# Two-block graph network in fp32: batches written out, waits carried by instructions, helper steps of block 2 placed anew over two PSUM banks, normalisation in transposed form

## Chip, cores and metric

One core of one Trainium2 chip. The metric is the device time of one execution in microseconds (us). Shapes: 8 batches (B) of 1024 nodes (N) with 128 features (D), a 1024 x 1024 adjacency matrix, 4 heads in the second block.

## The reference

Both blocks work on each batch. All is fp32.

```python
h = relu(layernorm(x))
# block 1: graph attention with one head
h = h @ W + b_lin
scores = h @ h.T * adj;  scores = where(scores == 0, -1e16, scores)
x = x + softmax(scores) @ h + b
h = relu(layernorm(x))
# block 2: spectral step, then a transformer layer
L_norm = 2 * adj / lam_max - I                     # lam_max: largest eigenvalue
h2 = relu(layernorm(L_norm @ h @ Wc + bc, g1, be1));  x1 = h2 + h
q, k, v = x1 @ Wq, x1 @ Wk, x1 @ Wv                # 4 heads of 32
o = softmax(where(adj > 0, q @ k.T / sqrt(32), -1e9)) @ v
x2 = layernorm(x1 + o @ Wo + bo, g2, be2)
m = gelu(x2 @ W1 + b1) @ W2 + b2
x = x + layernorm(x2 + m, g3, be3)
```

## The kernel before

SBUF tiles have 128 partitions; a batch is 8 tiles of 128 nodes. PSUM has 8 banks of 512 fp32 columns (`banks`). The five engines each run their own list of instructions in order, and semaphores tie them together. TensorE is called PE here, VectorE DVE, ScalarE ACT, GpSimd POOL and SyncE SP.

**Block 1** (`block1`) runs over 8 batches, each in 8 units, one tile of rows each. A unit: PE makes the scores (L1081), DVE marks what is masked (L883), POOL scales the mark (L698), DVE adds it and takes the maximum (L889), ACT does exp with the row sum (L773), PE transposes (L1092), DVE and ACT copy the halves out (L904, L784), PE multiplies with the values (L1104). Beside it run the power iteration for the eigenvalue (L1051) and the next batch's preparation. The function `batches` writes batch 0 and batch 7 out and puts batches 1 to 6 into a Fori loop that has two batches in its body, so that it jumps back twice. The last batch and the tail `TAIL1` prepare batch 0 of block 2.

**Block 2** (`block2`) runs over 8 batches in 32 units each (8 tiles of rows times 4 heads), again with batches 1 to 6 in a Fori loop of two. The units are the backbone, in three stages that trail each other:

- PE makes the scores of two units at once (L1854, a pair; banks 0 to 3). It may start when DVE has read the pair before (`low_done`).
- DVE adds the mask and takes the minimum into `prob` (L1689, `low_unit`), which frees the scores' banks.
- ACT does exp one unit later (L1525).
- Two units later PE transposes the row in 8 pieces into banks 4 and 5 (L1865, `transpose_unit`), and needs both banks empty. The low half is copied to `pt` by DVE (L1698, `evac_lo`), or by ACT (L1535) for the units in `LO_BY_SCALAR`; the high half always by ACT (L1546, `evac_hi`).
- Each 8 units make a quarter. Its attention output is summed in bank 6 in two halves (L1880, `values_half`), at units 10 and 12 after the quarter's start (`AV_AT`), and copied to `oT` by ACT (L1555, `copy_out`).

**Helper steps** stand between these. In the same loop over the units, batch n+1 is prepared (names in `PREP2`) and batch n-1 is finished (`POST2`). One table, `BESIDE`, gives for each unit which steps come in its first half and in its second; all five engines walk the same table and each does its part of a step. Steps in `BANKED` fill a PSUM bank by PE and have it copied out by ACT or DVE, all on bank 7 (`aux`), counted by one pair of semaphores, `aux_ready` and `aux_free`: PE waits for the copy of the banked step before it. The steps, in the order of the data:

- preparation: `ln1_stats` (DVE), `ln1_relu` (ACT, L281), `h1t` (PE transposes, L377; ACT copies to `fT`, L286), `g` (times Wc, L384; ACT copies, L289), `gsplit` and `gmid` (split in three bf16 parts by DVE and POOL), `ag` (graph step, 4 tiles per half, L396; DVE, L353), `lng_*` (layer norm, DVE and POOL), `lng_relu` (DVE), `x1t` (L377, L286), `q`, `k` (L428; ACT), `v` (L384; ACT), `qstack` and `kstack` (DMAs that swap head pairs)
- finish: `or` (PE transposes `oT`, L377; DVE multiplies by 1/row sum, L1647), `ot` (PE transposes the result back, L377; ACT copies to `fT`, L1508), `wo` (times Wo, L384; DVE adds, L1652), `ln2_*`, `x2t` (L377, L1508), `w10` to `w13` (times W1, L1830; ACT adds the bias, L1514), `gelu` (ACT, L1520, with a table load before and after), `w20`, `w21` (times W2, L1838; DVE, L1667), `ln3_*`, and the store by SP (L1370)

Batch 7 has a shorter table, `BESIDE_LAST`, and the steps `FINAL_AT`, which finish batch 7 itself in three pieces; there the normalisation is already transposed: POOL spreads 1/row sum over columns (L1475), PE transposes it (L1914), DVE multiplies `oT` by it (L1742).

A wait goes through a function `hold` on DVE, POOL and SP, so that it sits on an instruction of its own:

```python
def hold(s, value):
    dve.wait_ge(s, value)
    dve.sem_inc(held_dve, 1)
```

Inside the loops the value waited for depends on the loop's register.

## Time and profile before

| | |
|---|---|
| median of 3 runs | 1356.7 us (1352.85 to 1357.03) |
| profiled execution | 1358.68 us, of which the span from first to last instruction 1356.9 us |
| PE busy | 1174.0 us (87%), 10222 matmuls |
| PE weight loads | 766.7 us (57%) |
| DVE busy | 893.9 us (66%) |
| ACT busy | 823.1 us (61%) |
| POOL busy | 399.9 us (29%) |
| DMA | 42.31 MB, 31 GB/s on average |
| chain that ended last | PE 40%, ACT 11%, DVE 8%, issue 6% of the span |

The busy times are those of the hardware profiler; a matmul's end is modelled, so that two that follow each other overlap by a little. In the timeline a row is a run of alike instructions: start in us from the span's start, busy us, engine, line, operation, what is written from what, count; in brackets the idle time of the engine before it and what ended it. "Issue" stands for idle time in which the engine waited for nothing that the profile shows.

### The profile page before, as it was taken

The page shows a single profiled execution, that of the slowest core. Times are in us where ns is not written, and L with a number is a line of the kernel's source. Part 1 is how long each engine was busy: PE and PEld are TensorE (multiplying, and loading weights), DVE is VectorE, ACT ScalarE, POOL GpSimd, SP SyncE. Part 2 cuts the span into 40 slices and gives each one's busy share as a digit, 9 for nine tenths or more (in the row PEclk, how much of TensorE's full clock was granted, in tenths as well). Part 3 has the DMA queues.
Part 4 walks back from the last instruction along what each step waited for, and adds up shares of the span by engine and source line. Part 5 has one row for each costly group of instructions (what it writes and reads, how often), then busy time and mean ns, then how long its engine had stood idle before and what let it go on. Part 6 is the DMA issues. An engine that isn't in the chain of part 4 may idle for free.

```text
span 1356.9 us, 28460 instructions
## 1 busy us (share of the span) xinstructions
PE 1174.0 (87%) x10222; PEld 766.7 (57%) x10222; DVE 893.9 (66%) x2105; ACT 823.1 (61%) x1465; POOL 399.9 (29%) x405
## 2 busy tenths in 40 slices
PE   4799999999995688898898889989978888998775
PEld 2455555555663465575575566656547556655544
DVE  4777667766743655666667667667656766767575
ACT  3444554455421657857847766875874786787653
POOL 3333333333420210232232324233223242422021
PEclk9799999999997899999999899999989999999887
DMA  6001101110102002002101200210210120021000
GB/s 194 16 1 32 32 0 31 31 31 0 32 17 55 16 2 71 1 2 55 48 2 38 67 2 14 63 28 2 71 34 1 32 71 2 17 55 33 16 16 16
DMA packets 64223, 42.31 MB, mean 31 GB/s; under 512 B 2272, under 2 KB 61024, under 8 KB 64096
## 3 DMA queue, kind: packets, MB, share of 16 engines
q1 hardware_dynamic: 64096, 40.64, 10.8%
q8 instruction: 77, 1.26, 0.4%
q14 instruction: 50, 0.41, 0.1%
HBM read 21.76 MB, written 12.58 MB: 25 GB/s over the span
## 4 chain that ended last, share of the span: by engine, by line
PE 40%; ACT 11%; DVE 8%; issue 6%; POOL 2%; DMA 0%; DVEq 0%; SPq 0%; ACTq 0%; POOLq 0%
PE banks L1865 10%; PE banks L1854 7%; PE banks L396 6%; PE banks L1880 5%; ACT prob L1525 4%; PE banks L384 3%; DVE prob L1689 3%; PE banks L1838 2%; PE banks L428 2%; PE banks L1830 2%; PE banks L377 2%; ACT h1x L281 1%; ACT pt L1546 1%; ACT pt L1535 1%; ACT hid L1520 1%
## 5 line engine op out<-in xcount | busy, mean ns | idle before, releaser
L1689 DVE CUSTOM_DVE_ANT_0 prob<-banks,off 128x1024 f32<-128x1024 f32 x256 | 310.1, 1217 | 184.7 <-PE banks L1854 181.8
L1525 ACT ACTIVATE prob<-prob,ntop 128x1024 f32<-128x1024 f32 x256 | 294.4, 1150 | 29.2 <-DVE ntop L1689 21.5
L1865 PE MATMUL banks<-ident,prob 128*128 128x128 f32 x2048 | 278.8, 280 | 34.7 <-ACT pt L1535 19.6
L1865 PEld LDWEIGHTS banks<-ident,prob 128*128 128x128 f32 x2048 | 230.2, 144 | 134.5 <-issue 100.1
L1546 ACT ACTIVATE pt<-banks 128x512 f32<-128x512 f32 x256 | 153.2, 599 | 94.8 <-PE banks L1865 92.8
L1854 PE MATMUL banks<-qk 32*128 32x512 f32 x512 | 149.0, 659 | 37.3 <-DVE ntop L1689 22.5
L1854 PE MATMUL banks<-kswap,qswap 32*128 32x512 f32 x512 | 149.0, 659 | 0.0
L773 ACT ACTIVATE prob<-banks,nmax 128x1024 f32<-128x1024 f32 x64 | 71.3, 1113 | 122.5 <-DVE nmax L895 122.4
L1081 PE MATMUL banks<-hT 128*128 128x512 f32 x256 | 129.3, 629 | 5.9 <-ACT prob L773 4.4
L1698 DVE COPY pt<-banks 128x512 f32<-128x512 f32 x164 | 112.3, 685 | 28.6 <-PE banks L1865 28.5
L1104 PE MATMUL banks<-pt,hrow 128*128 128x512 f32 x256 | 119.9, 593 | 0.7 <-DVE pt L904 0.7
L1880 PE MATMUL banks<-pt,vrow 128*32 128x256 f32 x1984 | 119.9, 382 | 0.0
L889 DVE CUSTOM_DVE_ANT_0 banks<-banks,z 128x1024 f32<-128x1024 f32 x64 | 78.9, 1232 | 52.7 <-POOL z L698 52.6
L698 POOL TENSOR_SCALAR z<-z 128x1024 bf16<-128x1024 bf16 x64 | 67.2, 1051 | 148.0 <-DVE z L883 144.4
L883 DVE SCALAR_TENSOR_TENSOR z<-banks,off 128x1024 bf16<-128x1024 f32 x64 | 77.9, 1218 | 27.7 <-PE banks L1081 26.3
L1535 ACT ACTIVATE pt<-banks 128x512 f32<-128x512 f32 x92 | 55.3, 601 | 66.7 <-PE banks L1865 66.6
L396 PEld LDWEIGHTS banks<-parts,adjT 128*128 128x128 fp8e4 x1536 | 86.5, 98 | 11.2 <-issue 11.1
L396 PE MATMUL banks<-parts,adjT 128*128 128x128 bf16 x1536 | 89.8, 219 | 1.4 <-DVE work L353 1.0
L1880 PEld LDWEIGHTS banks<-pt,vrow 128*32 128x32 f32 x1984 | 58.1, 109 | 42.2 <-issue 10.2
L1854 PEld LDWEIGHTS banks<-qk 32*128 32x128 f32 x512 | 39.3, 187 | 71.7 <-issue 36.3
L1092 PEld LDWEIGHTS banks<-ident,prob 128*128 128x128 f32 x512 | 60.7, 144 | 21.9 <-issue 20.4
L1081 PEld LDWEIGHTS banks<-hT 128*128 128x128 f32 x256 | 46.0, 195 | 46.1 <-issue 40.5
(189 smaller groups left out, 1726.5 us busy)
## 6 DMA issues: line engine op xcount, KB each, us to landing
xin<-in_x SPq DMA_DIRECT2D x8, 512.0 KB, 4.7
pt<-in_adj SPq DMA_DIRECT2D x8, 512.0 KB, 9.9
after_block<-xn SPq DMA_DIRECT2D x8, 512.0 KB, 3.5
h1x<-after_block SPq DMA_DIRECT2D x8, 512.0 KB, 4.0
x_of_two_batches<-h1x SPq DMA_DIRECT2D x8, 512.0 KB, 3.2
qswap<-qk SPq DMA_DIRECT2D x16, 256.0 KB, 3.4
hid<-x_of_two_batches SPq DMA_DIRECT2D x7, 512.0 KB, 5.7
hid<-after_block SPq DMA_DIRECT2D x7, 512.0 KB, 4.1
```

What stands on the lines that cost most here:

```text
L396: ins = nc.tensor.matmul(aux[:, P * q:P * (q + 1)], adjT[:, j, P * t:P * (t + 1)], gparts[part][:, j, :], start=(j == 0 and part == 0), st ...
L883: nc.vector.scalar_tensor_tensor(out=z[:, u % 2, :], in0=scores[u % 2], scalar=0.0, in1=off[:, u, :], op0=ALU.is_equal, op1=ALU.max).then_ ...
L889: nc.vector.tensor_tensor_reduce(scores[u % 2], scores[u % 2], z[:, u % 2, :], 1.0, -3.0e38, ALU.add, ALU.max, top[:, u:u + 1]).then_inc(t ...
L1081: ins = nc.tensor.matmul(scores[u % 2][:, HALF * k:HALF * (k + 1)], hT[:, par, P * u:P * (u + 1)], hT[:, par, HALF * k:HALF * (k + 1)], st ...
L1104: ins = nc.tensor.matmul(obank, hrow[:, par, j, :], pt[:, gpar, j, :], start=(j == 0), stop=(j == T - 1))
L1525: nc.scalar.activation(prob[:, u % SLOTS, :], prob[:, u % SLOTS, :], ACT.Exp, bias=ntop[:, u:u + 1], scale=-1.0, accum_out=den[:, par, u:u ...
L1546: nc.scalar.activation(pt[:, q % 2, HT:T, h, P * i:P * (i + 1)], banks[:, BANK_T + 1, :].rearrange("p (t n) -> p t n", t=HT), ACT.Copy)\
L1689: nc.vector.tensor_tensor_reduce(prob[:, u % SLOTS, :], scores[u % 2], off[:, u // H, :], 1.0, 3.0e38, ALU.add, ALU.min, ntop[:, u:u + 1]) ...
L1698: nc.vector.tensor_copy(pt[:, q % 2, 0:HT, h, P * i:P * (i + 1)], banks[:, BANK_T, :].rearrange("p (t n) -> p t n", t=HT)).then_inc(ptlo_d ...
L1854: ins = nc.tensor.matmul(banks[:, 2 * a + k, :], q, keys, start=True, stop=True, tile_position=(r, 0))
L1865: ins = nc.tensor.transpose(banks[:, BANK_T + half, P * q:P * (q + 1)], prob[:, u % SLOTS, P * t:P * (t + 1)], ident[:, :])
L1880: ins = nc.tensor.matmul(banks[HD * h:HD * (h + 1), BANK_O, 0:QN], vrow[:, par, j, HD * h:HD * (h + 1)], pt[:, q % 2, j, h, :], start=(j = ...
```

## The change

1. **Batches written out.** `batches` has no Fori loop any more in either block; all 8 batches are plain code, so every value waited for is a constant.
2. **Waits at instructions.** `hold` is a wait alone, without the increment of a semaphore of its own. The one pair `aux_ready`, `aux_free` of block 2 is replaced by a pair for each kind of step (`filled_...`, `freed_...`), and the w1 steps' copies raise theirs directly.
3. **Block 2, steps placed anew.** PE walks `BESIDE`, the other engines walk a table of their own, `ASIDE`. The copies of the transposed scores are dealt out anew: `LO_BY_SCALAR` has 15 units instead of 12, and the high halves of the 6 units in `HI_BY_VECTOR` are DVE's. In the pairs of `PAIRED` DVE masks both units ahead of its other work. Each of the 8 graph tiles is a step of its own.
4. **The O bank as second spare bank.** The steps in `ON_O` use bank 6, between two quarters of the attention output. `bank_order` walks the tables and gives each step the use of its bank that it must wait for.
5. **Transposed normalisation.** `or` and `ot` go. DVE makes 1/row sum and POOL spreads it over columns (`rden`), PE transposes that (`rt0`, `rt1`, 8 transposes), DVE multiplies `oT` by it into `fTq`, which `wo` reads. `x2t` and `w1` use `fTq` too.

```diff
 BESIDE = {
-    0: (["ln1_stats0"], []), 1: ([], ["ln1_stats1"]), 3: (["ln1_relu0"], ["ln1_relu1"]), 4: ([], ["h1t0"]),
-    5: (["h1t1"], ["x1b"]), 6: (["g0"], ["g1", "or0", "gsplit", "or1"]), 7: ([], ["ot0"]),
-    8: (["ot1"], ["wo0", "gmid"]), 10: (["wo1"], ["ln2_stats0", "ln2_stats1"]), 11: (["ag0a"], []),
-    12: (["ag0"], ["ln2_apply0"]), 13: ([], ["ag1a", "ln2_apply1", "ag1"]), 15: (["lng_stats0"], ["x2t0"]),
-    16: (["lng_stats1", "x2t1"], ["w10"]), 17: (["w11"], ["lng_apply0", "lng_apply1"]), 18: ([], ["w12"]),
-    19: (["w13"], ["lng_relu", "keep"]), 20: (["gelu"], []), 21: (["w20"], ["w21"]),
-    22: (["x1t0"], ["x1t1", "ln3_stats0"]), 23: (["q0"], ["q1", "qstack"]), 24: (["v0"], ["ln3_stats1", "v1"]),
-    25: (["k0"], ["k1", "kstack"]), 27: ([], ["ln3_apply0"]), 28: (["ln3_apply1"], []),
+    4: ([], ["h1t0"]), 5: ([], ["h1t1"]), 6: ([], ["g0", "g1", "rt0"]), 7: (["rt1"], []), 8: (["wo0"], []),
+    9: (["wo1"], []), 10: ([], ["ag0a", "ag0b", "ag0c"]), 11: (["ag0"], []), 13: ([], ["ag1a", "ag1b"]),
+    14: ([], ["ag1c", "x2t0"]), 15: (["ag1"], []), 16: (["x2t1"], ["w10"]), 17: ([], ["w11"]), 18: (["w12"], ["w13"]),
+    21: (["w20"], ["w21"]), 22: (["x1t0"], []), 23: (["x1t1", "q0"], []), 24: ([], ["v0"]), 25: (["q1"], ["v1"]),
+    26: (["k0", "k1"], []),
 }
+ASIDE = {
+    0: ([], ["ln1_stats0"]), 1: ([], ["ln1_stats1", "x1b"]), 3: (["ln1_relu0"], ["ln1_relu1"]),
+    5: ([], ["h1t0", "rden"]), 6: (["h1t1"], ["g0", "rt0", "g1"]), 7: (["rt1", "gsplit"], []), 8: (["wo0"], []),
+    9: (["gmid"], []), 10: (["wo1", "ln2_stats0"], ["ln2_stats1"]), 11: (["ln2_apply0", "ag0", "ln2_apply1"], []),
+    14: ([], ["lng_stats0"]), 15: (["x2t0"], ["ag1"]), 16: (["x2t1"], ["lng_stats1", "w10"]),
+    17: ([], ["w11", "lng_apply0"]), 18: (["lng_apply1"], ["w12"]), 19: (["w13"], ["gelu"]),
+    20: (["lng_relu"], ["keep"]), 21: (["w20"], ["w21"]), 22: (["x1t0"], []), 23: (["x1t1", "q0"], ["ln3_stats0"]),
+    24: (["ln3_stats1"], ["v0"]), 25: (["q1", "v1"], ["qstack"]), 26: (["k0", "k1"], ["kstack"]),
+    27: ([], ["ln3_apply0", "ln3_apply1"]),
+}
 ...
+ON_O = ('ag1', 'g1', 'h1t1', 'k1', 'v0', 'v1', 'w21', 'wo0', 'x1t1')
-LO_BY_SCALAR = (1, 9, 12, 14, 23, 25, 26, 27, 28, 29, 30, 31)
+LO_BY_SCALAR = (7, 9, 10, 11, 13, 14, 19, 22, 23, 25, 26, 28, 29, 30, 31)
+HI_BY_VECTOR = (3, 12, 17, 23, 28, 29)
+PAIRED = (0, 6, 7, 10, 13)
 ...
         def hold(s, value):
 
             nc.gpsimd.wait_ge(s, value)
-            nc.gpsimd.sem_inc(held_pool, 1)
 ...
         def batches(eng, body):
-            body(0, 0, 0)
-            with eng.Fori(0, (B - 2) // 2) as i:
-                for k in (1, 2):
-                    body(i * 2 + k, k % 2, None)
-            body(B - 1, (B - 1) % 2, B - 1)
+            for bt in range(B):
+                body(bt, bt % 2, bt)
 ...
+        def bank_order():
+
+            last, before = {}, {}
+            for bt in range(B):
+                table = tables(bt)[0]
+                for u in range(UNITS):
+                    for half in (0, 1):
+                        if half == 1:
+                            found = quarters(u, AV_AT[0])
+                            if found and (bt > 0 or not found[1]):
+                                q, ago = found
+                                g = (bt - ago) * (T // QT) + q
+                                before["O", g] = last.get(BANK_O)
+                                last[BANK_O] = (oT_done, g + 1)
+                        for s in table[u][half]:
+                            if s not in BANKED and s not in CONV:
+                                continue
+                            n = bt + 1 if s in PREP2 or s in CONV else bt - 1
+                            name = s[:3] + "a" if s in CONV else s
+                            whole = s[:3] if s in CONV else s
+                            if (name, n) not in before:
+                                before[name, n] = last.get(number(whole))
+                                last[number(whole)] = P2.freed(whole, n) if s in PREP2 else freed(whole, n)
+            before["end"] = last[BANK_AUX]
+            return before
 ...
+                if s == "rden":
+
+                    pool.wait_ge(rden_done, n + 1)
+                    if n > 0:
+                        pool.wait_ge(*filled("rt1", n - 1))
+                    nc.gpsimd.tensor_copy(rdx[:, :].rearrange("p (u d) -> p u d", d=HD), bc(rden[:, :], HD)).then_inc(rdx_done, 1)
 ...
-                    nc.scalar.activation(hidT[:, HALF * k:HALF * (k + 1)], bank, ACT.Identity, bias=b1_col[:, k // 2:k // 2 + 1])\
-                        .then_inc(hid_done, 1)
-                    act.wait_ge(hid_done, n * 4 + k + 1)
-                    act.sem_inc(aux_free, 1)
+                    nc.scalar.activation(hidT[:, HALF * k:HALF * (k + 1)], bank_of(s), ACT.Identity, bias=b1_col[:, k // 2:k // 2 + 1])\
+                        .then_inc(post_free["w1"], 1)
 ...
-                if s in ("or0", "or1"):
-                    dve.wait_ge(aux_ready, value)
-                    by_head = lambda a: a.rearrange("p (g d) -> p g d", d=HD)
-                    nc.vector.tensor_tensor(by_head(flat(post[:, tiles, :])), by_head(bank),
-                                            bc(rden[:, HT * H * k:HT * H * (k + 1)], HD), ALU.mult).then_inc(aux_free, 1)
+                if s in ("rt0", "rt1"):
+                    if k == 0:
+                        dve.wait_ge(oT_done, (n + 1) * (T // QT))
+                    dve.wait_ge(*filled(s, n))
+                    nc.vector.tensor_tensor(fTq[:, HALF * k:HALF * (k + 1)], bank_of(s), oT[:, HALF * k:HALF * (k + 1)], ALU.mult)\
+                        .then_inc(post_free["rt"], 1)
                 if s in ("wo0", "wo1"):
-                    dve.wait_ge(aux_ready, value)
+                    if k == 0:
+                        dve.wait_ge(out_done, n * 16 + 16)
+                    dve.wait_ge(*filled(s, n))
 ...
                 for u in range(UNITS):
-                    low_unit(bt, u)
+                    paired = u // 2 in PAIRED
+                    if u % 2 == 0 or not paired:
+                        low_unit(bt, u)
+                    if u % 2 == 0 and paired:
+                        low_unit(bt, u + 1)
                     aside(0, u)
```

In batch 7 the tables `BESIDE_LAST` and `ASIDE_LAST` keep the old places, with `rden` at unit 3 and `rt0`, `rt1` at 4 in place of `or` and `ot`, and `wo` at 6 and 7.

## Rows read from the trace of the kernel before

**Rows 1.** Windows: us, PE, PEld, DVE, ACT, POOL busy (count), PE clock, DMA share, GB/s

```profile
215.90:304.70 88.80, 87.19 (x575) 51.32 (x574) 63.10 (x141) 43.85 (x81) 30.57 (x48) 0.98 0.09 24
...
445.50:547.30 101.80, 84.00 (x818) 56.53 (x819) 61.29 (x133) 70.38 (x129) 15.63 (x12) 0.96 0.09 25
...
658.10:773.60 115.50, 100.62 (x971) 68.37 (x970) 75.89 (x186) 80.95 (x145) 36.22 (x25) 0.97 0.13 35
...
884.20:1000.40 116.20, 100.31 (x972) 68.10 (x970) 75.69 (x185) 80.87 (x144) 36.20 (x25) 0.97 0.13 35
...
1111.20:1221.80 110.60, 98.31 (x970) 66.96 (x969) 75.74 (x182) 80.49 (x144) 36.23 (x25) 1.00 0.10 28
1221.80:1326.10 104.30, 86.80 (x754) 56.14 (x757) 74.14 (x166) 70.14 (x121) 19.18 (x15) 0.93 0.07 20
```

**Rows 2.** Timeline of PE at a jump of block 2's loop and at its exit

```profile
990.42 1.07 PE L1865 MATMUL banks<-ident,prob 128*128 128x128 f32 x8 [1.04 <-ACT pt L1535]
996.05 1.22 PE L1854 MATMUL banks<-qk 32*128 32x512 f32 x2 [4.56 <-issue]
...
1217.44 1.07 PE L1865 MATMUL banks<-ident,prob 128*128 128x128 f32 x8 [1.04 <-ACT pt L1535]
1218.44 0.70 PE L1854 MATMUL banks<-qk 32*128 32x512 f32 x2
```

**Rows 3.** Timeline of PE at a jump of block 1's loop

```profile
253.18 0.60 PE L1039 MATMUL banks<-ident,hT 128*128 128x128 f32 x4
253.61 1.88 PE L1081 MATMUL banks<-hT 128*128 128x512 f32 x4
```

**Rows 4.** Waits of PE in one plain batch, 1111.2 to 1221.8: us in total, times, longest

```profile
PE banks L1865 <- ACT pt L1535: 4.1, 5, 1.0
PE banks L1854 <- DVE ntop L1689: 2.5, 3, 1.6
PE banks L1830 <- ACTq L1517: 1.6, 2, 0.8
PE banks L1838 <- ACT hid L1520: 1.2, 1, 1.2
PE banks L377 <- DVE post L1647: 0.8, 1, 0.8
PE banks L377 <- ACT fT L286: 0.8, 1, 0.8
PE banks L377 <- ACT work L289: 0.8, 1, 0.8
PE banks L428 <- ACT fT L286: 0.7, 1, 0.7
PE banks L428 <- ACT vrow L299: 0.7, 1, 0.7
```

**Rows 5.** Instructions by line, 1000.4 to 1111.2: count, busy us, mean ns, idle before

```profile
L1546 ACT ACTIVATE pt<-banks 128x512 f32<-128x512 f32 x33 | 19.7, 598 | 9.8 <-PE banks L1865 9.5
...
L1698 DVE COPY pt<-banks 128x512 f32<-128x512 f32 x20 | 13.7, 685 | 3.1 <-PE banks L1865 3.1
```

**Rows 6.** Timeline of PE, 4 transposes of ot1 and what follows

```profile
1134.94 0.66 PE L377 MATMUL banks<-ident,post 128*128 128x128 f32 x4
1135.43 1.04 PE L1865 MATMUL banks<-ident,prob 128*128 128x128 f32 x8
```

**Rows 7.** Instructions of L1475: duration in ns, least, median, most

```profile
L1475 POOL COPY work<-rden x3: 397/400/611, 1290.9 to 1330.7; 128x256 f32<-128x256 f32 x2, 128x512 f32<-128x512 f32 x1
```

**Rows 8.** Windows of the two ends of a plain batch, columns as in rows 1

```profile
1111.20:1143.00 31.80, 26.35 (x241) 18.15 (x239) 21.79 (x47) 24.36 (x47) 10.79 (x8) 1.00 0.05 15
...
1209.00:1221.80 12.80, 10.60 (x100) 6.33 (x99) 8.26 (x18) 11.56 (x23) 4.74 (x2) 1.00 0.19 53
```

**Rows 9.** Waits of PE in block 2's last batch, 1221.8 to 1326.1

```profile
PE banks L1865 <- DVE pt L1698: 9.1, 9, 3.9
```

**Rows 10.** Waits of PE in block 2's first batch, 445.5 to 547.3

```profile
PE banks L1854 <- DVE ntop L1689: 7.5, 5, 3.4
```

More of the change, by code:

```diff
@@ L99 @@
 BESIDE = {
[8 rows of a table removed]
-}
-POST2 = ("x1b", "or0", "or1", "ot0", "ot1", "wo0", "wo1", "ln2_stats0", "ln2_stats1", "ln2_apply0", "ln2_apply1", "x2t0", "x2t1",
-         "w10", "w11", "w12", "w13", "gelu", "w20", "w21", "ln3_stats0", "ln3_stats1", "ln3_apply0", "ln3_apply1")
-BANKED = ("h1t0", "h1t1", "g0", "g1", "ag0", "ag1", "x1t0", "x1t1", "q0", "q1", "k0", "k1", "v0", "v1",
-          "or0", "or1", "ot0", "ot1", "wo0", "wo1", "x2t0", "x2t1", "w10", "w11", "w12", "w13", "w20", "w21")
-PREP2 = [s for u in sorted(BESIDE) for half in BESIDE[u] for s in half if s not in POST2]
-BESIDE_LAST = {
[1 row of a table removed]
[5 rows of a table added]
+}
+ASIDE = {
[8 rows of a table added]
+}
+BESIDE_LAST = {
+    4: (["rt0"], ["rt1"]), 6: ([], ["wo0"]), 7: (["wo1"], []),
+    13: (["x2t0"], ["x2t1"]), 14: ([], ["w10", "w11"]), 15: (["w12"], ["w13"]), 17: (["w20"], ["w21"]),
+}
+ASIDE_LAST = {
[1 row of a table added]
     9: (["ln2_stats0"], ["ln2_stats1"]), 11: (["ln2_apply0"], ["ln2_apply1"]), 13: (["x2t0"], ["x2t1"]),
@@ L120 @@
 }
+ON_O = ('ag1', 'g1', 'h1t1', 'k1', 'v0', 'v1', 'w21', 'wo0', 'x1t1')
+AV_AT = (10, 12)
+LO_BY_SCALAR = (7, 9, 10, 11, 13, 14, 19, 22, 23, 25, 26, 28, 29, 30, 31)
+HI_BY_VECTOR = (3, 12, 17, 23, 28, 29)
+PAIRED = (0, 6, 7, 10, 13)
+COPY_AT = 12
+POST_KINDS = {"rt": 2, "wo": 2, "x2t": 2, "w1": 4, "w2": 2}
+PREP_KINDS = {"h1t": 2, "g": 2, "ag": 2, "x1t": 2, "q": 2, "k": 2, "v": 2}
+PREP2 = ("ln1_stats0", "ln1_stats1", "ln1_relu0", "ln1_relu1", "h1t0", "h1t1", "g0", "g1", "gsplit", "gmid", "ag0a", "ag0b", "ag0c",
+         "ag0", "ag1a", "ag1b", "ag1c", "ag1", "lng_stats0", "lng_stats1", "lng_apply0", "lng_apply1", "lng_relu", "keep",
+         "x1t0", "x1t1", "q0", "q1", "qstack", "v0", "v1", "k0", "k1", "kstack")
+BANKED = ("h1t0", "h1t1", "g0", "g1", "ag0", "ag1", "x1t0", "x1t1", "q0", "q1", "k0", "k1", "v0", "v1",
+          "rt0", "rt1", "wo0", "wo1", "x2t0", "x2t1", "w10", "w11", "w12", "w13", "w20", "w21")
+CONV = ("ag0a", "ag0b", "ag0c", "ag0", "ag1a", "ag1b", "ag1c", "ag1")
 UNITS = T * H
@@ L194, in prep_buffers @@
     res_done = sem("res_done")
+    ready = {kind: sem("filled_" + kind) for kind in PREP_KINDS}
+    free = {kind: sem("freed_" + kind) for kind in PREP_KINDS}
     return dict(zip(PREP_NAMES, (
@@ L1808, in _, with post_step @@
             pe.wait_ge(weights_in, 16 * NV)
[L1810 to L1812 removed]
+            before = bank_order()
+            needs = {"wo0": "rt0", "wo1": "rt1", "w10": "x2t0", "w11": "x2t1", "w12": "x2t0", "w13": "x2t1"}
+            def post_step(s, n):
                 k = int(s[-1])
[L1814 to L1816 removed]
+                bank = bank_of(s)
+                if before[s, n] is not None:
+                    pe.wait_ge(*before[s, n])
+                if s in needs:
+                    pe.wait_ge(*freed(needs[s], n))
+                if s in ("rt0", "rt1"):
                     if k == 0:
[L1818 to L1821 removed]
+                        pe.wait_ge(rdx_done, n + 1)
+                    for q in range(HT):
+                        t = HT * k + q
+                        ins = nc.tensor.transpose(bank[:, P * q:P * (q + 1)], rdx[:, P * t:P * (t + 1)], ident[:, :])
                 if s in ("wo0", "wo1"):
[L1823 removed]
+                    for q in range(HT):
+                        t = HT * k + q
+                        ins = nc.tensor.matmul(bank[:, P * q:P * (q + 1)], fTq[:, P * t:P * (t + 1)], wts["o"][:, :],
+                                               start=True, stop=True)
                 if s in ("x2t0", "x2t1"):
```

396 lines of the change are left out of this document (198 added, 198 removed), and 2 rows, old and new, of tables (ASIDE_LAST, BESIDE_LAST).

## The prediction

> **What bounds the kernel now.** I read the stages first, then the kernel's two loops, then the waits of PE inside one batch.
>
> The busy time by stage [rows 1] is cut at the first exp of a batch. Two batches of block 1 take 88.8 us with PE busy for 87.19: block 1 is bound by PE, and at most 1.6 us of it is idle. In block 2 the batches come in two lengths. Four of the six middle ones take 110.6 to 110.8 us (one stands there), the other two 115.5 and 116.2. The longer ones hold the end of a pass through the Fori loop of two batches. The first batch takes 101.8 us (no steps of a batch before it), the last 104.3 us. In a plain middle batch PE is busy for 98.3 us, ACT for 80.5, DVE for 75.7. So PE is nearest to its limit, 12.3 us short of it, and neither DVE nor ACT has more than 35 us to spare.
>
> Where a pass of block 2's loop ends [rows 2], PE starts 8 transposes at 990.42 and the next scores at 996.05, 5.63 us later; the idle time before them, 4.56 us, is called issue, so no work was waited for. At the exit of the same loop, where nothing jumps, the same two follow each other in 1.00 us (1217.44, 1218.44). The scores after the jump are also slower (2 of them in 1.22 us, not 0.70), as the granted clock of this batch averages 0.97 where plain ones have 1.00. In block 1, whose loop also jumps twice, the step ahead of such a jump (L1039) and the scores behind it (L1081) follow without idle time [rows 3]. What the jumps cost is thus block 2's alone.
>
> PE's waits in one plain batch [rows 4] fall into three kinds. **Bank waits**: PE wants bank 7 for the next helper step while ACT or DVE still copies the last one out. They are 1.6 (the w1 steps), 0.8, 0.8 and 0.8 (h1t1, or0, or1), 0.7 and 0.7 (q0, k0): 5.4 us. **Gelu**: 1.2 us before w20. **Rate waits**: 4.1 us for ACT's copies of the transposed scores, 2.5 us for DVE's masked row, which frees the scores' banks: 6.6 us, mostly at both ends of the batch, where no helper step fills PE. The sum, 13.2, is the idle time give or take the edges of the window.
>
> **The change, part by part.**
>
> Loops written out. The two jumps of block 2 go: 115.5 + 116.2 - 2 x 110.7 = 10.3 us [rows 1]. Block 1 gives nothing for its two [rows 3]. The register operations go as well; they ran beside busy engines and I cost them at nothing. The Trainium skill (Runtime: NRT & Kernel Launch, Instruction fetch mechanics) says that a taken jump to a target outside the two pages at hand makes the engine wait for a fetch, while a straight stream is fetched ahead. By that rule alone block 1's two jumps would cost like block 2's, and the sum would fall by 10 us more; the trace agrees in block 2 and not in block 1, and since [rows 3] leave no gap there that could go, this gets no chance of its own.
>
> Waits at instructions instead of at a semaphore increment of their own. What can be won outside block 2's batches is bounded by PE's idle time there, 1.6 us in two batches of block 1 [rows 1]: 0 to -6.4 us for eight. Most of these waits are met before the engine comes to them. I take -1.5, nearest to nothing.
>
> A second bank, and PE's steps on a table of their own. Bank 6 lies idle between two copies of the attention output; h1t1, g1, wo0, ag1, w21, x1t1, v0, v1 and k1 go there. Step by step: h1t0/h1t1 now differ in bank (0.8 gone). g0, g1, rt0: rt0 waits for g0's copy, which runs while PE does g1 (0.8 gone). x1t1 stands between x1t0 and q0 (0.7 gone), and scores and k0 stand between v1 and k1 (0.7 gone). The four w1 steps stay on bank 7. w10 and w11 are now parted by 8 transposes, and w12 follows after a pair of scores; but w13 comes straight behind transposes 16, whose copy ACT does ahead of w12's own. That copy and w12's take about 0.6 us each [rows 5], so a wait of up to 1.3 us comes back; I take 0.8. Net: -5.4 + 0.8 = -4.6 us (or1's wait goes with the next part; bounds -5.4 and -2).
>
> Normalisation in transposed form. or0, or1, ot0, ot1 were 16 transposes with two copies by DVE and two by ACT; rt0, rt1 are 8 transposes and two multiplications by DVE. PE saves 8 transposes, two groups of 4 at 0.49 each [rows 6]: -1.0 us. The two DVE operations stay (bank times an SBUF tile, as before). POOL gains a broadcast of 1024 columns; it took 400 ns for 256 columns and 611 for 512 [rows 7], so about 1.0 us, behind which only rt0 waits, with g0 and g1 on PE meanwhile: nothing. wo0 now waits for the store of the batch before last, which was issued at the batch's start, eight units earlier: nothing. x2t and w1 have their own tile fTq, so nothing waits there for the preparation's fT.
>
> Gelu one half unit earlier, w20 where it was. Between w13 and w20 PE has 8 transposes, scores, 8 transposes and an attention half, some 5 us, against a table load and gelu on ACT: -1.0 (bounds -1.2 and 0).
>
> Copies dealt out anew. DVE loses 3 low halves and gains 6 high ones, +3 x 0.685 = 2.1 us, so 77.8; ACT gains 3, loses 6 and the two copies of ot, -5 x 0.6 = -3.0, so 77.5 [rows 1, 5]. Of units 28 and 29, where ACT does exp and two copies per unit, it now does one. That, and pair 0 with both masks ahead of a copy, eases the rate waits of 6.6 us; two of the four units at the end keep ACT's two copies. I take -1.5 (bounds -4 and +2).
>
> What is late next: DVE. From unit 28 over the seam to the attention quarter at unit 10, which took 12.8 + 31.8 = 44.6 us, PE was busy for 37.0, ACT for 35.9 and DVE for 30.1 [rows 8]. By the new deal DVE gains five copies there (low halves of units 27 and 1, high halves of 3, 28 and 29), 3.4 us, and stands at 33.5; ACT loses the same five and the two of ot, and stands at 31.7; PE at 36.0. Three engines in lockstep, all over 31 of what I hope to be 41 us, won't leave PE without waits. I charge +1.5 us of new ones per batch (bounds 0 and +5, half of the 9.1 us that PE waits for DVE's copies in the last batch, where DVE is fullest [rows 9], and a little over).
>
> A middle batch: -4.6 - 1.0 - 1.0 - 1.5 + 1.5 = -6.6 us, 104.1 instead of 110.7. Six of them: -39.6.
>
> The first batch has the same kind of bank waits but for the batch before, and 7.5 us of waits for DVE's masked rows [rows 10], while DVE gets more copies: -3 (bounds -6 and +1). The last loses 1.0 of transposes and gets more copies for the same DVE: 0 (bounds -3 and +4).
>
> **Sum**: 1358.7 (the profiled execution; span 1356.9) - 10.3 - 39.6 - 3 - 0 - 1.5 = 1304.3 us. The median of the runs, 1356.7, is 2.0 below the profiled one, so 1302.
>
> **The rivals.**
>
> PE at its own pace. If the ready-made order hides nearly every wait, a middle batch comes down to PE's 98.3 - 1.0 us plus some 2: 99.3. Six times 4.8 more than forecast: about 1273. For it: the bank waits are a clean gap each. Against it: the rate waits are no matter of banks, and the account of [rows 8]. Chance 0.15.
>
> DVE and ACT take over. The gaps close on PE, but the copies and masks set the pace, and a middle batch stays between 106.5 and 110.7: 1317 to 1342, about 1332 with 109. For it: both engines end near 78 us busy in unequal stretches, and two of the waits that go stood in stretches where DVE was the releaser just after. The variant that the second bank isn't free when wanted belongs here: bank 6 must be copied out before each attention quarter at units 2, 10, 18 and 26 (wo0 by DVE ahead of 10, k1 by ACT at 26); late there, PE stops with the quarter. Chance 0.25.
>
> Slower: code fetching. Every batch now is code that is run once. If the straight stream had to wait for its fetch as after a jump, at 5.5 us each (115.5 and 116.2 against 110.7), then once per newly written batch, 12 times, would be +66: 1368. It decides from the tenth such stop on, against 54.4 us of gain. Against it: batch 0 into the loop, both second batches of a pass and the exit from the loop are straight code too, and show 1.00 us where the jump shows 5.63 [rows 2]. Chance 0.05, with milder forms that end near no change.
>
> That the waits don't merge into the instructions changes only the -1.5.
>
> **Numbers.** Forecast, 101.5 to 106.5 us a middle batch (1287 to 1317): 0.55. With the rivals at 0.15, 0.25 and 0.05 the time is 1302; the range 1277 to 1333 leaves out the lower half of the first rival, the upper third of the second, and the third. A measurement of this kernel can tell 0.3%, 4 us, from no change. Faster 0.94, same 0.02, slower 0.04.
>
> **What the changed profile would show.** Right: no idle time called issue of over 1 us on PE inside block 2, eight batches with no 115s among them, middle ones at about 104 with PE busy for 97; no wait of L377 or L428 steps for a copy; about 1 us before w13; DVE's and ACT's copies as what is left, around the seam of two batches. Block 1's batches as they were, 44 us each. Wrong: waits for DVE's copies of over 8 us per batch (second rival), waits called issue on PE in straight code (third), or waits of the attention's first half for the bank.

## The result, and the profile after

The changed kernel takes 1248.8 us (median of 4 runs, 1246.1 to 1252.1) against 1356.3 before: ratio 0.921, 95% interval 0.919 to 0.923. The forecast was 1302 us with a range of 1277 to 1333, so the kernel is 53 us faster than said and outside the range. The profiled execution took 1250.95 us.

Busy time by engine of the kernel after, from the page (share of the span, instructions):

```profile
span 1247.8 us, 25629 instructions
...
PE 1138.8 (91%) x10166; PEld 754.4 (60%) x10166; DVE 901.4 (72%) x2129; ACT 794.7 (64%) x1427; POOL 407.0 (33%) x412
```

The windows of the kernel after, cut at the first exp of a batch as in [rows 1], columns as there. They are two batches of block 1, the seam from block 1's last exp to block 2's first, then block 2's first batch, a middle one and the last:

```profile
205.40:290.30 84.90, 84.90 (x573) 50.91 (x572) 62.12 (x141) 44.27 (x80) 30.49 (x48) 1.00 0.09 26
376.60:423.90 47.30, 30.26 (x222) 19.36 (x220) 16.72 (x51) 8.26 (x14) 2.05 (x3) 0.85 0.19 50
423.90:516.60 92.70, 82.53 (x818) 56.30 (x819) 62.80 (x133) 67.36 (x126) 15.65 (x12) 0.97 0.11 27
1012.00:1111.10 99.10, 95.66 (x963) 66.18 (x962) 76.82 (x188) 76.56 (x140) 39.04 (x27) 1.00 0.11 31
1111.10:1218.00 106.90, 87.36 (x754) 56.16 (x756) 76.02 (x168) 67.51 (x117) 18.45 (x16) 0.92 0.05 16
```

The six middle batches now take 99.1 us each, with none of 115 among them. Beside 98.31 of 110.6 before [rows 1], PE is busy for 95.66 of 99.1. Block 1 stands at 84.90 of 84.90, busy all the time, at full clock.

PE's waits in that middle batch of the kernel after (us in total, times, longest); all of them, where before there were nine groups with 13.2 us [rows 4]:

```profile
PE banks L1948 <- ACT pt L1594: 1.4, 3, 0.7
PE banks L1948 <- DVE pt L1757: 0.9, 1, 0.9
PE banks L1901 <- DVE fTq L1704: 0.9, 1, 0.9
PE banks L1937 <- DVE ntop L1748: 0.4, 1, 0.4
```

L1948 are the transposes and L1937 the scores, so the rate waits are down to 2.7 us. Of the bank waits one is left, L1901: rt1 wants bank 7, which DVE's multiplication for rt0 still reads. No idle time called issue stands inside block 2.

Stage by stage, with the forecast's own terms (us; both profiled executions):

| stage | before | after | change | forecast |
|---|---|---|---|---|
| to block 1's last exp | 393.1 | 376.6 | -16.5 | -1.5 |
| seam | 52.4 | 47.3 | -5.1 | 0 |
| block 2, first batch | 101.8 | 92.7 | -9.1 | -3 |
| six middle batches | 674.5 | 594.5 | -80.0 | -49.9 |
| last batch | 104.3 | 106.9 | +2.6 | 0 |
| tail, and outside the span | 32.6 | 33.0 | +0.4 | 0 |
| profiled execution | 1358.7 | 1251.0 | -107.7 | -54.4 |

Thirty of the missing 53 us lie in the middle batches (5.0 each), fifteen in block 1, eleven in the seam and the first batch; the last batch and the tail give three back.

### The profile page after: what moved, and what is told of

The parts are those of the page before. It is cut to its first block, busy times and chain, and to the rows that moved or that the text cites. A ratio compares the mean times of both kernels' runs of the same rounds, so it can differ in the third digit from the quotient of the medians.

```text
span 1247.8 us, 25629 instructions
## 1 busy us (share of the span) xinstructions
PE 1138.8 (91%) x10166; PEld 754.4 (60%) x10166; DVE 901.4 (72%) x2129; ACT 794.7 (64%) x1427; POOL 407.0 (33%) x412
## 4 chain that ended last, share of the span: by engine, by line
PE 46%; DVE 12%; issue 3%; ACT 3%; POOL 2%; DMA 0%; SPq 0%; DVEq 0%; ACTq 0%; POOLq 0%
PE banks L1948 13%; PE banks L1937 9%; PE banks L1964 6%; PE banks L416 6%; DVE prob L1748 6%; PE banks L1921 2%; PE banks L444 2%; PE banks L408 2%; POOL rstd_next L271 2%; PE banks L401 1%; DVE stats_next L338 1%; DVE work L354 1%; ACT h1x L308 1%; PE banks L1905 1%; DVE pt L1757 1%
## 5 line engine op out<-in xcount | busy, mean ns | idle before, releaser
L1584 ACT ACTIVATE prob<-prob,ntop 128x1024 f32<-128x1024 f32 x256 | 294.0, 1148 | 44.7 <-DVE ntop L1748 44.7
L1948 PEld LDWEIGHTS banks<-ident,prob 128*128 128x128 f32 x2048 | 228.2, 143 | 144.6 <-issue 99.1
L1948 PE MATMUL banks<-ident,prob 128*128 128x128 f32 x2048 | 279.7, 280 | 26.3 <-DVE pt L1757 16.5
L1937 PE MATMUL banks<-qk 32*128 32x512 f32 x512 | 148.1, 655 | 15.4 <-DVE ntop L1748 8.5
L1605 ACT ACTIVATE pt<-banks 128x512 f32<-128x512 f32 x208 | 123.8, 595 | 48.9 <-PE banks L1948 48.9
L1937 PE MATMUL banks<-kswap,qswap 32*128 32x512 f32 x512 | 148.1, 655 | 0.0
L1111 PE MATMUL banks<-hT 128*128 128x512 f32 x256 | 126.2, 617 | 5.2 <-ACT prob L804 3.7
L1594 ACT ACTIVATE pt<-banks 128x512 f32<-128x512 f32 x116 | 68.9, 594 | 65.7 <-PE banks L1948 65.6
L1757 DVE COPY pt<-banks 128x512 f32<-128x512 f32 x140 | 95.9, 685 | 20.3 <-PE banks L1948 20.3
L1964 PEld LDWEIGHTS banks<-pt,vrow 128*32 128x32 f32 x1984 | 58.1, 109 | 42.2 <-issue 10.3
L268 POOL TENSOR_SCALAR ve_next<-mv_next 128x8 f32<-128x8 f32 x16 | 3.2, 198 | 234.0 <-DVE mv_next L347 234.0
L1122 PEld LDWEIGHTS banks<-ident,prob 128*128 128x128 f32 x512 | 59.7, 142 | 20.8 <-issue 19.1
## 6 DMA issues: line engine op xcount, KB each, us to landing
pt<-in_adj SPq DMA_DIRECT2D x8, 512.0 KB, 10.3
```

What stands on the lines that cost most here:

```text
L1111: ins = nc.tensor.matmul(scores[u % 2][:, HALF * k:HALF * (k + 1)], hT[:, par, P * u:P * (u + 1)], hT[:, par, HALF * k:HALF * (k + 1)], st ...
L1584: nc.scalar.activation(prob[:, u % SLOTS, :], prob[:, u % SLOTS, :], ACT.Exp, bias=ntop[:, u:u + 1], scale=-1.0, accum_out=den[:, par, u:u ...
L1605: nc.scalar.activation(pt[:, q % 2, HT:T, h, P * i:P * (i + 1)], banks[:, BANK_T + 1, :].rearrange("p (t n) -> p t n", t=HT), ACT.Copy)\
L1757: nc.vector.tensor_copy(pt[:, q % 2, 0:HT, h, P * i:P * (i + 1)], banks[:, BANK_T, :].rearrange("p (t n) -> p t n", t=HT)).then_inc(ptlo_d ...
L1937: ins = nc.tensor.matmul(banks[:, 2 * a + k, :], q, keys, start=True, stop=True, tile_position=(r, 0))
L1948: ins = nc.tensor.transpose(banks[:, BANK_T + half, P * q:P * (q + 1)], prob[:, u % SLOTS, P * t:P * (t + 1)], ident[:, :])
```

## What block 1 and the seam looked like before

These rows of the kernel before stand in none of [rows 1] to [rows 10]. First, PE's waits in the two batches of block 1 of [rows 1], then what follows such a wait behind `xn`, and three short windows, one in every second batch:

```profile
PE banks L1033 <- DVEq L915: 1.1, 1, 1.1
PE banks L1051 <- DVE xn L967: 0.5, 1, 0.5
```

```profile
95.67 1.76 PE L1051 MATMUL banks<-vp,qk 128*128 128x3 bf16 x64 [0.48 <-DVE xn L967]
97.30 2.60 PE L1081 MATMUL banks<-hT 128*128 128x512 f32 x4
```

```profile
98.50:101.90 3.40, 2.99 (x10) 1.59 (x9) 2.46 (x5) 1.64 (x3) 0.34 (x2) 0.50 0.00 0
187.20:190.60 3.40, 3.40 (x9) 1.43 (x8) 2.53 (x5) 1.65 (x4) 0.20 (x1) 0.50 0.00 0
276.00:279.40 3.40, 3.40 (x9) 1.46 (x8) 2.65 (x5) 1.58 (x3) 0.20 (x1) 0.50 0.00 0
```

The idle time is small, 1.6 us in two batches. But some 2.5 us after the wait of 0.5 us ends (at 95.67, 184.93 and 273.64), PE's granted clock stands at half, its lower level of 1.2 GHz, for 3.4 us, and PE counts as busy in it (3.40 of 3.40 in two of the three). By an estimate that is 1.7 us of work at full clock stretched to 3.4, and no column of idle time shows it. The column that does is the clock: 0.98 in [rows 1], 1.00 after.

DVEq L915 is the sequencer of DVE raising `aux_free` in the power iteration. Line L912 reduces the products; behind it stand a `hold` for that same result, with its increment, and only then the increment that PE waits for.

The seam, PE's timeline of the kernel before and of the kernel after, from the transposes of x1t to the k steps:

```profile
421.86 1.94 PE L377 MATMUL banks<-ident,h1x 128*128 128x128 f32 x8 [6.17 <-DVE h1x L368]
424.49 3.78 PE L428 MATMUL banks<-fT,w_q 128*128 128x512 f32 x4 [0.69 <-ACT fT L286]
428.95 3.78 PE L384 MATMUL banks<-w_v,fT 128*128 128x128 f32 x16 [0.69 <-ACT qk L293]
433.42 1.98 PE L428 MATMUL banks<-fT,w_k 128*128 128x512 f32 x4 [0.69 <-ACT vrow L299]
```

```profile
405.36 1.94 PE L401 MATMUL banks<-ident,h1x 128*128 128x128 f32 x8 [6.17 <-DVE h1x L392]
407.22 3.08 PE L444 MATMUL banks<-fT,w_q 128*128 128x512 f32 x4
410.14 2.01 PE L408 MATMUL banks<-w_v,fT 128*128 128x128 f32 x16
411.99 1.98 PE L444 MATMUL banks<-fT,w_k 128*128 128x512 f32 x4
```

From 421.86 to 433.42 it took 11.56 us, now 6.63. Three waits of 0.69 are gone, because each kind of step now has a semaphore pair of its own: before, one counter made q wait for the second copy of x1t though the bank it fills was free. The runs below bear this out: from block 1's last exp to block 2's first, the seam takes 52.3 to 54.2 us in all kernels with the one pair (before, u1, u2, u3) and 47.0 to 48.2 in all with a pair for each kind, also with one bank (a3, a7) and in the old places (b1). The clock rises sooner as well: the same 16 matmuls of v take 2.01 us, not 3.78.

## The experiments: block 1 and the waits

Kernels beginning with u and the one beginning with b are named by what they have; those beginning with a and c are the changed kernel with something taken back or added. "Middle" is the length of a middle batch of block 2.

**u1: the kernel before, with its batches written out and nothing else.**

```diff
-            with eng.Fori(0, (B - 2) // 2) as i:
-                for k in (1, 2):
-                    body(i * 2 + k, k % 2, None)
+            for bt in range(1, B - 1):
+                body(bt, bt % 2, None)
```

> The kernel before with the batches written out in both blocks and nothing else. Block 1 lost 16.5 us in the changed kernel, of which I had forecast 1.5. Theory: it was the increments after each wait, so here block 1 stays at 44 to 44.5 us a batch, block 2 loses the 10.3 us of its two jumps, and the time is about 1346. Rival: it was the register operations and waits on registers, which go here; then block 1 falls to about 42.4 us a batch and the time is about 1330 or less, with block 2's plain batches below 110.7 too.

Measured 1342.2 us, ratio 0.990 (0.988 to 0.992). All middle batches take 110.6 to 110.7 us, so block 2's jumps were worth 10.3 us as forecast. Block 1's last exp came at 385.6 instead of 393.1: 7.5 us that the forecast had at nothing, and between theory and rival. At most a small part of them are jumps. The six batches of the loop took 44.7, 44.5, 44.5, 44.2, 44.5 and 43.8 before, and each now takes 43.2 to 43.5. The second and the fourth, which end with a jump, gain 1.2 and 1.0 us, no more than the first, third and fifth; the sixth, which ends without one, gains 0.6. So both jumps together can hold about 1 us of the gain. The seam and block 2's first batch took 2.0 and 1.6 us more than before, so the whole fell by less than 17.8. The window of two of its batches in u1 shows the clock back at 1.00, and its waits show where the rest is:

```profile
211.30:297.70 86.40, 85.32 (x574) 50.74 (x573) 62.96 (x142) 43.62 (x80) 30.48 (x48) 1.00 0.09 25
```

```profile
PE banks L1031 <- DVEq L913: 1.1, 2, 0.5
```

With constants in place of register values the wait behind xn went, and the half clock is gone too. That this wait alone brings the half clock about wasn't tried: the waits of 0.54 to 1.0 us that u1 keeps, all for DVE's sequencer, are followed by none.

**u2: u1 without the increments behind the waits.**

```diff
             def hold(s, value):
 
                 dve.wait_ge(s, value)
-                dve.sem_inc(held_dve, 1)
```

> The same, and no increment after a wait any more; tables, banks and normalisation of block 2 as before. Theory: block 1 falls to 42.4 us a batch and the stretch between the blocks by some 5 us, about 1322; block 2's middle batches keep their bank waits and stay within 1.5 us of 110.7. Rival (registers): as the run with the batches written out alone, within 3 us.

Measured 1327.1 us, ratio 0.978 (0.976 to 0.980). Block 1's batches fall to 42.4 us, as in the kernel after, and end at 377.3. Middle 109.9 us, 0.7 less. The whole is 5 us above what was expected, as the seam did not shrink: it takes 54.1 us, with all three waits of 0.69, and k's four matmuls at half clock as well:

```profile
417.57 3.78 PE L425 MATMUL banks<-fT,w_k 128*128 128x512 f32 x4 [0.69 <-ACT vrow L298]
```

Two batches of block 1:

```profile
206.10:291.00 84.90, 84.90 (x573) 50.91 (x572) 62.07 (x141) 44.28 (x81) 30.50 (x48) 1.00 0.09 26
```

So the loop and the increments explain block 1 but for 0.7 us (393.1 to 377.3 here, 376.6 in the changed kernel). Written out and with merged waits, the kernel is 29 us faster before any step of block 2 has moved.

**a1: the changed kernel with block 1 as before** (loop, registers, increments).

```diff
-            for bt in range(1, B - 1):
-                body(bt, bt % 2, None)
+            with eng.Fori(0, (B - 2) // 2) as i:
+                for k in (1, 2):
+                    body(i * 2 + k, k % 2, None)
...
+                dve.sem_inc(held_dve, 1)
```

> The changed kernel with block 1 as it was: Fori loop, registers, increments after the waits. Both theories: block 1 takes 44.4 us a batch again, about 1249 + 15 = 1264, and block 2 stays at 99.1 us a batch; this tells whether block 1's gain is its own or came with something shared.

Measured 1264.6 us, ratio 0.933 (0.931 to 0.934): 15.8 us more, nearly all of it in block 1 (last exp at 391.7 and not 376.6, clock 0.98 there again, middle 99.1), as expected.

**a2: the changed kernel with all increments back.**

```diff
                 dve.wait_ge(s, value)
+                dve.sem_inc(held_dve, 1)
```

> The changed kernel with the increment after each wait that goes through the hold function, in both blocks, and everything else as changed, batches written out. Theory (increments): block 1 back at 44 us a batch, 1249 + 13 or more, 1262 to 1275. Rival (registers): within 4 us of 1249.

Measured 1269.9 us, ratio 0.936 (0.935 to 0.938): 21.1 us more, within what was expected. But block 1 has only 9.6 of them (last exp at 386.2); its batches take 43.2 to 43.5 us as in u1, and not the expected 44. Middle 100.8 to 101.0, so the increments cost 1.8 us a batch here, and only 0.7 in the old layout (u1 to u2). A likely reason, not tried, is that with fewer other waits on PE less hides them.

## The experiments: block 2

**u3: u2 with the transposed normalisation alone**, steps in the old places, one bank.

```diff
-                    ins = P2.turn(oT, k, False, bank)
-                if s in ("ot0", "ot1"):
-                    ins = P2.turn(post, k, True, bank)
+                    ins = P2.turn(rdx, k, False, bank)
```

> The kernel before with batches written out and no increments after waits (1327 us, 109.9 us a middle batch), plus the transposed normalisation alone: or transposes the spread 1/row sum, ot goes, all on bank 7 and in the old places. It takes 8 transposes (1.0 us), the wait of or1 for a copy (0.8) and the gap behind ot0 (0.6) off PE. Theory (PE with its waits is the path): 107.4 to 108.5 us a middle batch, 1308 to 1318 in all. Rival (DVE and ACT set the pace there): within 3 us of 1327.

Measured 1321.5 us, ratio 0.973 (0.971 to 0.975), middle 109.4: 0.5 us less than u2, short of what was expected. PE's busy time fell by 0.9 (98.31 to 97.41), as 8 transposes fewer should. But the wait before the second step remains, now for DVE's `fT`, 0.9 us, and the wait for the masked row grew from 2.1 to 2.4.

**a6: the changed kernel with the 8 transposes of rt made twice.**

```diff
-                    for q in range(HT):
...
+                    for _ in range(2):
+                        for q in range(HT):
```

> The changed kernel with rt0 and rt1 transposed twice into the same bank: 8 more transposes a batch on PE, 1.0 us (0.49 for each 4). Theory (PE runs at its own pace, 95.7 of 99.1 us busy): each of seven batches gets 0.8 to 1.0 us longer, 1254 to 1256. Rival (DVE or ACT set the pace around unit 6): under 2 us in all.

Measured 1253.8 us, ratio 0.923 (0.921 to 0.925), middle 99.8: 0.7 us more for 0.8 us more of PE's work, just under what was expected. In the new layout PE's work passes to the time nearly whole; in the old one only 0.5 of 0.9 did.

**a3: the changed kernel with one spare bank** (only ag1 stays on bank 6).

```diff
-ON_O = ('ag1', 'g1', 'h1t1', 'k1', 'v0', 'v1', 'w21', 'wo0', 'x1t1')
+ON_O = ('ag1',)
```

> The changed kernel with only ag1 left on bank 6, all other helper steps on bank 7, tables as changed. Theory: the bank waits come back (h1t1, g1, rt0, wo1, q0, v1, k1: 0.7 to 0.9 us each), 104 to 106 us a middle batch, 1282 to 1300 in all. Rival: the separate table for PE parts the steps well enough, and the second bank is worth under 1 us a batch, under 1256.

Measured 1309.2 us, ratio 0.965 (0.963 to 0.967): the second bank is worth 60 us in the new places, more than was expected (8.4 in each middle batch, 7.8 in the first). Middle batches alternate between 106.7 and 108.3. Their windows, and PE's waits in the longer one without those that the changed kernel has too:

```profile
956.00:1062.70 106.70, 97.50 (x962) 66.28 (x961) 76.94 (x188) 77.20 (x139) 37.28 (x26) 1.00 0.12 33
1062.70:1171.00 108.30, 99.12 (x962) 67.18 (x961) 76.93 (x188) 77.26 (x139) 39.29 (x27) 0.98 0.10 28
```

```profile
PE banks L444 <- ACT fT L313: 1.8, 1, 1.8
...
PE banks L401 <- ACT fT L313: 1.1, 1, 1.1
...
PE banks L444 <- ACT vrow L325: 0.7, 1, 0.7
PE banks L444 <- ACT qk L322: 0.7, 1, 0.7
PE banks L1901 <- ACT work L316: 0.7, 1, 0.7
PE banks L408 <- ACT work L316: 0.7, 1, 0.7
```

These six sum to 5.7 us. PE's busy time is 1.8 above the changed kernel's 95.66, and in every second batch a stretch of half clock adds 1.6. Per batch that is 5.7 + 1.8 + 0.8 = 8.3, the whole of 107.5 - 99.1 = 8.4.

**b1: the changed kernel with the steps in their old places**, old deal of the copies and no pairs in `PAIRED`, but two banks and the transposed normalisation.

```diff
-    4: ([], ["h1t0"]), 5: ([], ["h1t1"]), 6: ([], ["g0", "g1", "rt0"]), 7: (["rt1"], []), 8: (["wo0"], []),
+    4: ([], ["h1t0"]), 5: (["h1t1"], []), 6: (["g0"], ["g1", "rt0", "rt1"]), 8: ([], ["wo0"]), 10: (["wo1"], []),
...
-LO_BY_SCALAR = (7, 9, 10, 11, 13, 14, 19, 22, 23, 25, 26, 28, 29, 30, 31)
-HI_BY_VECTOR = (3, 12, 17, 23, 28, 29)
-PAIRED = (0, 6, 7, 10, 13)
+LO_BY_SCALAR = (1, 9, 12, 14, 23, 25, 26, 27, 28, 29, 30, 31)
+HI_BY_VECTOR = ()
+PAIRED = ()
```

> The changed kernel with the steps back in their old places (the unit table of the kernel before for all engines), the old deal of the copies and no pairs, but with the second bank and the transposed normalisation. With one bank this layout took 109.4 us a middle batch (transposed normalisation alone, 1321.5 us in all). Theory (the bank alone removes the waits of PE behind copies out of bank 7, wherever the steps stand): some 5.4 us of such waits go, 103 to 105 us a middle batch, 1282 to 1298 in all. Rival (the second bank and the new places need each other, as in the old places steps of the same bank still follow at once and bank 6 is in use when wanted): over 107 us a middle batch, 1305 or more.

Measured 1294.7 us, ratio 0.953 (0.952 to 0.955), middle 106.4. The whole time is in the theory's range, the middle batch between theory and rival: 3.0 us less than u3's 109.4. Of the 26.8 us against u3, 18 are the middle batches', 4.3 the first batch's and 4.9 the seam's. The seam's are not the bank's: b1 also has a semaphore pair for each kind of step, which u3 lacks, and `x2t` and `w1` on their own tile. So 3.0 us is the bank with these two; a7, which has both and one bank, suggests that they do little in a middle batch. PE's waits that are left beside those for the scores' copies and masks:

```profile
PE banks L1912 <- ACT hid L1574: 1.6, 2, 0.8
PE banks L1920 <- ACT hid L1578: 1.2, 1, 1.2
PE banks L1900 <- DVE fTq L1703: 0.9, 1, 0.9
PE banks L443 <- ACT qk L318: 0.6, 1, 0.6
PE banks L400 <- ACT oT L1613: 0.3, 1, 0.3
```

The w1 steps, gelu and rt1 behind rt0 are matters of place, not of bank; h1t1 now waits for bank 6 itself (L400, behind the copy of the attention's output).

**a7: the changed kernel with one bank, old deal, no pairs**: the new places alone.

```diff
-ON_O = ('ag1', 'g1', 'h1t1', 'k1', 'v0', 'v1', 'w21', 'wo0', 'x1t1')
+ON_O = ('ag1',)
...
-HI_BY_VECTOR = (3, 12, 17, 23, 28, 29)
-PAIRED = (0, 6, 7, 10, 13)
+HI_BY_VECTOR = ()
+PAIRED = ()
```

> The changed kernel with one bank, the old deal of the copies and no pairs, so that only the new places of the steps are left beside the transposed normalisation. With the old places this took 109.4 us a middle batch; with the new places, new deal and one bank 107.5. Theory (new places only serve the second bank): 108.5 to 110.5 us a middle batch, 1313 to 1330 in all. Rival (the new places win by themselves, as gelu and the w1 steps are parted): under 107.5 us, 1306 or less.

Measured 1317.5 us, ratio 0.970 (0.968 to 0.971). Middle batches take 108.7 us twice, then 110.4 once, 109.3 on average: the new places alone give nothing beside u3's 109.4, as expected. What they save at the w1 steps and gelu comes back around x1t, q and v (waits of 1.8, 1.5 and 1.1 us on bank 7). The 4 us less than u3 in the whole time stand in the seam (47.8 and not 52.3 us).

**a4: the changed kernel with the old deal of the copies.**

```diff
-LO_BY_SCALAR = (7, 9, 10, 11, 13, 14, 19, 22, 23, 25, 26, 28, 29, 30, 31)
-HI_BY_VECTOR = (3, 12, 17, 23, 28, 29)
+LO_BY_SCALAR = (1, 9, 12, 14, 23, 25, 26, 27, 28, 29, 30, 31)
+HI_BY_VECTOR = ()
```

> The changed kernel with the copies of the transposed scores dealt as before (12 low halves by ScalarE, all high halves by ScalarE). Theory: the rate waits come back from 2.7 towards 6.6 us a batch, 102 to 104 us a middle batch, 1267 to 1285 in all. Rival: the banks were the whole gain and the deal is worth under 1 us a batch, under 1256.

Measured 1266.7 us, ratio 0.933 (0.932 to 0.935), middle 101.9, both at the lower edge of what was expected: the deal is worth 2.8 us a batch, and it sits in the two rows for the copies (1.4 and 0.9 with the new deal):

```profile
PE banks L1948 <- ACT pt L1594: 3.5, 4, 1.0
PE banks L1948 <- DVE pt L1757: 2.1, 4, 0.9
```

**a5: the changed kernel without pairs.**

```diff
-PAIRED = (0, 6, 7, 10, 13)
+PAIRED = ()
```

> The changed kernel with no pairs in which DVE masks both units ahead of its other work. Theory (PE starts the next two units' scores when both masks are through, so the pairs at units 0, 6, 7, 10 and 13 save a wait of PE each time): 0.5 to 1.5 us more a middle batch, 1253 to 1259 in all, with waits of the scores for DVE's masked row. Rival (DVE is off the path there): within 0.3 us a middle batch, 1247 to 1251.

Measured 1249.8 us, ratio 0.920 (0.919 to 0.922). Middle 99.4, so 0.3 us a batch in the trace, with the wait of the scores for the masked row at 1.2 us instead of 0.4. In the whole time it can't be told from the changed kernel: the rival was right. Its last batch is shorter than the changed kernel's 106.9 us:

```profile
1114.20:1216.80 102.60, 84.71 (x755) 54.12 (x757) 75.61 (x168) 67.30 (x117) 19.43 (x16) 0.95 0.06 17
```

**c1: the changed kernel, with rt1 on bank 6, and with ACT making all high halves in the last batch.** This was the attempt at a better one.

```diff
-ON_O = ('ag1', 'g1', 'h1t1', 'k1', 'v0', 'v1', 'w21', 'wo0', 'x1t1')
+ON_O = ('ag1', 'g1', 'h1t1', 'k1', 'rt1', 'v0', 'v1', 'w21', 'wo0', 'x1t1')
...
+        def hi_by_vector(n, u):
+
+            return u in HI_BY_VECTOR and n != END
...
-                        if late(bt, u, 2)[1] in HI_BY_VECTOR:
+                        if hi_by_vector(*late(bt, u, 2)):
```

> The changed kernel with two edits: rt1 fills bank 6 instead of bank 7, where it waits 0.9 us a batch for the multiplication that empties bank 7 of rt0; and the last batch, where PE waits 6.5 us for DVE's copies, has all high halves copied by ACT as before. Theory: 0.3 to 0.9 us less in each of seven batches and 2 to 4 us less in the last, 1239 to 1246 in all. Rival (each wait that goes comes back as the next one of the same length, as ACT and DVE are behind too): within 2 us of the changed kernel, 1247 to 1251.

Measured 1247.9 us, ratio 0.919 (0.918 to 0.920), not to be told from the changed kernel and in the rival's range. A middle batch, the last batch and the tail in its windows, and its waits in that middle batch:

```profile
1013.60:1112.70 99.10, 95.80 (x963) 66.19 (x962) 76.84 (x188) 76.67 (x140) 39.34 (x27) 1.00 0.11 31
1112.70:1215.10 102.40, 84.18 (x746) 54.45 (x748) 73.02 (x163) 70.11 (x123) 18.11 (x16) 0.95 0.06 17
1215.10:1246.90 31.80, 16.58 (x179) 13.52 (x170) 15.72 (x62) 7.87 (x14) 5.73 (x8) 0.74 0.06 17
```

```profile
PE banks L1952 <- DVE pt L1761: 1.2, 2, 0.9
PE banks L1952 <- ACT pt L1598: 1.0, 2, 0.7
PE banks L1941 <- DVE ntop L1752: 0.6, 2, 0.4
PE banks L1905 <- ACT work L316: 0.2, 1, 0.2
```

The wait of 0.9 before rt1 is gone, and the batch still takes 99.1. What is left lies behind ACT and DVE, who had not been waiting for rt1 alone; that part of the rival held. The last batch did lose 4.5 us (106.9 to 102.4), but the tail grew by 2.0, at clock 0.74 instead of 0.79:

```profile
1218.00:1247.80 29.80, 15.05 (x170) 12.50 (x162) 16.48 (x63) 7.90 (x13) 5.73 (x8) 0.79 0.06 18
```

A part of both is the cut between them: 8 matmuls fewer stand ahead of it (746 and 754) and 9 more behind it (179 and 170). Last batch and tail together take 134.2 us here, 134.2 in a5 (new deal, no pairs), 135.3 in a4 (old deal, with pairs), 132.3 in b1 (neither) and 136.7 in the changed kernel. By these the new deal lengthens the end, and so do the pairs; but the changed kernel's own runs lie 6.0 us apart, so one profiled execution of each does not show it. Block 2's first exp was 1.3 us later in this execution.

## Why the prediction was wrong, step by step

- **Jumps of block 2, -10.3**: right (u1).
- **"What can be won outside block 2's batches is bounded by PE's idle time there"**: this step failed, twice. As a bound it was wrong, since idle time was not all that could go: u1 and u2 together took 3.9 us out of two batches of block 1 (88.8 to 84.9) with 1.6 us of idle time in them. Some 1.7 of the rest was busy time at half clock. The loop with its register operations, costed at nothing since they "ran beside busy engines", was worth 7.5 us (u1), the increments some 8 more (u2). And taken as read, the bound covers block 1 alone; the seam, with its three waits of 0.69 us, stands in none of the rows and got no term. Together 20 us. The Trainium skill (Runtime: NRT & Kernel Launch, Instruction fetch mechanics) has a taken jump wait for a fetch only where its target is outside the two pages at hand; the forecast took that for granted in block 1, where by block 2's price it would have given 10 us at two places. The trace agrees in block 2. In block 1 the gain is spread over the batches, with no more than about 1 us at the two jumps; whether their targets were at hand no run here shows.
- **Second bank and places, -4.6 a middle batch with w13's wait coming back**: the size was right, the reasoning in part. All the bank waits of [rows 4] went (-5.4), and w13 doesn't wait: its place is the second half of unit 18, behind the attention's half, not straight behind transposes 16. What came back instead is rt1's 0.9 us behind rt0, which I had counted as gone with or1. The runs also show that neither part does this alone: bank alone -3.0, places alone 0, both -7.5 (109.4 to the 101.9 of a4, which has the gelu term below and the pairs in it; the pairs are worth 0.3 in a5).
- **Gelu, -1.0**: right, its 1.2 us are gone.
- **The deal of the copies, -1.5, and +1.5 for DVE as what is late next**: this step failed by most. Rate waits fell from 6.6 to 2.7 us, so the two terms together are -3.9 where I had 0. a4 puts 2.8 of a middle batch down to the deal; 0.9 of the rate waits had gone with loop and increments already (6.6 to 5.7 in u2). My account of [rows 8] added up busy time of three engines and called them "in lockstep"; but 33.5 us of DVE in a stretch of 41 leaves a fifth free. It also missed unit 7, whose low half ACT takes over in that stretch, so that DVE gains four copies there and not five (32.8). The sum of DVE's work is not what held PE: with the new deal DVE is busy for 76.8 us a batch, 75.1 in a4, and yet PE waits less for its copies (0.9 and 2.1). That leaves the order of the copies as the likely cause; it wasn't tried by itself.
- **Transposes, -1.0**: right on PE's busy time (u3: 0.9, a6: 0.8).
- **Not in the sum**: PE's busy time fell by 2.65 us, of which the transposes are about 0.85. The other 1.8 went with the waits. [rows 6] shows how: four transposes count as 0.66 us, though the next matmul starts 0.49 after they began. Where work follows, the 0.17 us fall on it and count once; ahead of a gap they count as busy time of their own. PE has 16 waits in the batch of [rows 4] and 6 now; 10 times 0.17 is 1.7, an estimate that covers nearly all of it. I had taken busy time as fixed and idle time as all that could go.
- **First batch, -3**: it gave -9.1. It has the same bank waits, and one-bank a3 stands at 100.5 there against 92.7. **Last batch, 0**: +2.6 in the profiled execution, within the bounds given; it is gone without the new deal there (c1) and without the pairs (a5), but the runs of one kernel differ by more.
- **The rivals**: "PE at its own pace" named 99.3 us a middle batch, and 99.1 came, in part by luck: it was put together from 97.3 busy and 2 idle, and came as 95.66 and 3.44. Its 1273 us was still 24 too long, for block 1, the seam and the first batch. It had the chance of 0.15 because of the lockstep account. "DVE and ACT take over" and "code fetching" did not happen: the waits for copies are 1.4 and 0.9 us in a middle batch, and no issue gap stands in block 2's straight code.

For a middle batch the sum in measured terms is: bank waits -5.4 + 0.9, gelu -1.2, rate waits -3.9, transposes -0.85, busy time that went with the waits -1.8, in all -12.25; measured -11.6 (110.7 to 99.1), as far as waits and windows can be matched ([rows 4] sum to 13.2 for 12.3 of idle time).

The path of the ratios: written out 0.990, merged waits 0.978, transposed normalisation 0.973, second bank (with the semaphore pairs, which shorten the seam) 0.953, new places (with pairs) 0.933, new deal 0.921.
